# State-space layer with FFN: B rows spread by DMA with the C rows, and other orders on the engines

**Trace summary.** How to read it: one execution, slowest core, us unless ns; L and a number is a source line. 1 busy time by engine, 2 the same in 40 slices (tenths; PEclk the granted TensorE clock), 3 DMA queues, 4 the chain that set the end, 5 groups by cost and what they waited for, 6 DMA issues and landing times.

```text
span 580.7 us, 6001 instructions
## 1 busy us (share of the span) xinstructions
PE 515.5 (89%) x1734; PEld 190.2 (33%) x1734; DVE 489.4 (84%) x249; ACT 483.0 (83%) x702; POOL 398.5 (69%) x174
## 2 busy tenths in 40 slices
PE   6868659889999999999999999999999999978975
PEld 3433213323333333333232333333333323322333
DVE  4537898979999999999999999998999999998610
ACT  3456787989999999999999999999999989876753
POOL 2106576767778687977777777868797878877730
PEclk9998798989999999999999999999999999999997
DMA  3136671817264553728091826355462818151000
GB/s 106 40 86 157 161 180 26 197 32 178 77 154 109 122 150 89 183 55 217 21 220 33 202 71 163 110 126 146 93 170 56 198 24 206 34 129 53 1 24 21
DMA packets 30527, 64.19 MB, mean 111 GB/s; under 512 B 6296, under 2 KB 8096, under 8 KB 30496
## 3 DMA queue, kind: packets, MB, share of 16 engines
q1 hardware_dynamic: 30496, 63.82, 44.4%
HBM read 9.27 MB, written 4.19 MB: 23 GB/s over the span
## 4 chain that ended last, share of the span: by engine, by line
PE 55%; ACT 15%; issue 13%; DVE 8%; POOL 4%; SPq 3%; DMA 1%; POOLq 0%; DVEq 0%
PE y_ps L701 8%; PE side L684 8%; PE side L660 7%; ACT decay L347 6%; PE side L726 5%; PE side L736 4%; SPq L209 3%; DVE state L579 3%; ACT L407 3%; ACT L347 3%; POOL state L288 3%; PE side L678 3%; DVE driven L568 2%; PE side L652 2%; PE side L708 2%
## 5 line engine op out<-in xcount | busy, mean ns | idle before, releaser
L288 POOL TENSOR_TENSOR state<-state,C_rep 128x2048 f32<-128x2048 f32 (+1 forms) x68 | 291.0, 4281 | 35.3 <-DVE state L579 35.3
L579 DVE TENSOR_TENSOR_SCAN state<-decay,driven 128x2048 f32<-128x2048 f32 (+1 forms) x68 | 283.2, 4165 | 3.2 <-ACT decay L347 1.9
L568 DVE SCALAR_TENSOR_TENSOR driven<-side,consts,rep 128x2048 f32<-128x2048 f32 (+1 forms) x68 | 151.7, 2231 | 22.7 <-PE side L684 16.6
L347 ACT ACTIVATE decay<-rep,neg_a 128x510 f32<-128x510 f32 (+1 forms) x272 | 166.2, 683 | 0.2
L726 PE MATMUL side<-x2r,w1c 128*128 128x512 f32 (+1 forms) x136 | 69.0, 613 | 27.3 <-ACT hid L407 18.8
L684 PE MATMUL side<-u,consts 128*128 128x512 f32 (+1 forms) x136 | 69.2, 591 | 4.1 <-DVE driven L568 4.1
L701 PE MATMUL y_ps<-state,gather 128*32 128x512 f32 (+1 forms) x544 | 65.9, 580 | 0.2 <-POOL state L288 0.2
L755 PE MATMUL side<-hid,w2c 128*128 128x512 f32 (+1 forms) x136 | 58.8, 577 | 0.0
L294 POOL TENSOR_TENSOR x2r<-x,rstd_b 128x512 f32<-128x512 f32 (+1 forms) x17 | 20.7, 1217 | 55.1 <-ACT rstd_b L399 55.1
L407 ACT ACTIVATE hid<-side,bias 128x512 f32<-128x512 f32 (+1 forms) x68 | 43.2, 660 | 17.0 <-PE side L726 16.8
L281 POOL TENSOR_TENSOR drive_in<-relu_pre,soft_pre 128x512 f32<-128x512 f32 (+1 forms) x17 | 20.5, 1205 | 53.0 <-ACT soft_pre L379 53.0
(11 more groups left out here) (113 smaller groups left out, 643.3 us busy)
## 6 DMA issues: line engine op xcount, KB each, us to landing
rep<-drive_in SPq DMA_DIRECT2D x240, 128.0 KB, 2.4
C_rep<-c_sb SPq DMA_DIRECT2D x60, 256.0 KB, 4.7
xf<-xT SPq DMA_DIRECT2D x15, 256.0 KB, 3.5
xb<-xT SPq DMA_DIRECT2D x15, 256.0 KB, 4.1
outT<-ob SPq DMA_DIRECT2D x15, 256.0 KB, 2.7
rep<-drive_in SPq DMA_DIRECT2D x32, 64.0 KB, 2.0
C_rep<-c_sb SPq DMA_DIRECT2D x8, 128.0 KB, 2.7
consts<-cols SPq DMA_DIRECT2D x1, 512.0 KB, 4.0
```

The costliest lines, as they stand in the source:

```text
L288: g.tensor_tensor(h, h, wide(C_rep[:, c % 2, i], c).unsqueeze(1).broadcast_to([P, JS, width(c)]), ALU.mult).then_inc(s_gate, 1)
L347: last = a.activation(starts(groups(decay[:, n % DECAYS], c)[:, j]), starts(wide(rep[:, c % 2, j], c)), ACT.Exp, scale=neg_a[:, JS * i + j ...
L568: v.scalar_tensor_tensor(groups(driven, c), wide(side[0], c).unsqueeze(1).broadcast_to([P, JS, width(c)]), col("bB")[:, i:i + 1], rep[:, c ...
L579: v.tensor_tensor_scan(state[:, n % STATES, 0:size], decay[:, n % DECAYS, 0:size], driven[:, 0:size], 0.0, ALU.mult, ALU.add).then_inc(s_s ...
```

**Starting point.**

- measured, median of 3 (lowest to highest): 581.84 us (581.73 to 582.51)
- the profiled execution: its own time, its span: 582.53 us, 580.7 us
- TensorE matmul busy: 515.5 us (89%)
- VectorE busy: 489.4 us (84%)
- ScalarE busy: 483.0 us (83%)
- GpSimd busy: 398.5 us (69%)
- hardware DMA queue: 63.82 MB, 44.4% of 16 engines
- chain of waits: TensorE 55%, ScalarE 15%, issue 13%, VectorE 8%, GpSimd 4%

**Reference program.**

```python
# x: (32, 256, 128) float32; D = 128 channels, N = 16 states
xn = _layernorm(x)
u = silu(conv3(xn, conv_w))                      # along the 256 tokens
BC = u @ W_bc + b_bc                             # (.., 32): B and C
Bcoeff, Ccoeff = jnp.split(BC, 2, axis=-1)
A = -jnp.exp(A_log)                              # (D, N)
dt = softplus((u @ W_dt + b_dt) @ W_dtp + b_dtp)
# h[t] = exp(dt[t] * A) * h[t-1] + B[t] * dt[t] * xn[t], per channel and state
# y[t] = sum over states of C[t] * h[t]
x = x + y + xn * Dcoeff
# FFN on layernormed x: layer_norm, w1 (ternary), gelu, layer_norm, w2 (ternary)
x = x + ffn(_layernorm(x))
```

**Change tried.** B and C rows come out of one matmul (`fill_BC`: 64 rows of B and 64 of C, each of the 32 rows four times) instead of one for C and four for B. ScalarE copies both to `bc_sb`, and DMA writes each unit's B rows to the 128 partitions of `B_rep`, as it did with C. `drive` is now a product of two SBUF operands, `B_rep` and `rep`, written to PSUM; it read `side[0]` in PSUM, a bias column and `rep`. `side[0]` is handed to other matmuls, and the banks and the waits of all small matmuls are dealt out anew. The orders of steps on TensorE, VectorE, ScalarE, GpSimd and the DMA queue are other ones. Some setup tiles share memory with working tiles, and the constants are 512 columns shorter.

```diff
 JS = P // LANES
 UNITS = 4
 PER = NSTATE // UNITS
+ROWS = P // (2 * UNITS)
 HID = 512
 HC = HID // P
 DECAYS = 4
 STATES = 3
 EPS = 1e-5
 RINT = 1.5 * 2.0 ** 23
-FIRST_BANK = (2, 1, 2, 1)
+FIRST_BANK = (0, 1, 2, 0)
 
 
...
 COLS = {}
 _at = 0
 for _name, _n in (("conv", 3), ("D", 1), ("bdtp", 1), ("g1", 1), ("lb1", 1), ("b1", HC), ("g2", HC),
-                  ("lb2", HC), ("b2", 1), ("bB", UNITS), ("bC", 1), ("Alog", UNITS * JS),
-                  ("wC", P), ("wB", UNITS * P), ("w1T", HID), ("w2T", HID)):
+                  ("lb2", HC), ("b2", 1), ("bBC", 1), ("Alog", UNITS * JS),
+                  ("wBC", P), ("w1T", HID), ("w2T", HID)):
     COLS[_name] = (_at, _n)
     _at += _n
 NCOLS = _at
...
@@ -118,7 +114,8 @@
         soft_pre = sb("soft_pre", [P, CHUNK])
         drive_in = sb("drive_in", [P, 2 * CHUNK])
         rep = sb("rep", [P, 2, JS, 2 * CHUNK])
-        c_sb = sb("c_sb", [P, 2, CHUNK])
+        bc_sb = sb("bc_sb", [P, 2, CHUNK])
+        B_rep = sb("B_rep", [P, 2, UNITS, CHUNK])
         C_rep = sb("C_rep", [P, 2, UNITS, CHUNK])
...
         ob = sb("ob", [P, 2, CHUNK])
 
 
+        w_raw = hid[:, 2:4, :]
+        w2g = hid_sq[:, 3, :].rearrange("p (k d) -> p k d", k=HC)
+        diag = x2[:, 0, :].rearrange("p (n d) -> p n d", n=4)
+        ones, avg_h = t1[:, 0:P], t1[:, P:2 * P]
+        dtw = var_t[0:8, 0:2 * P + 1]
         wtmp = hid[:, 0:2, :]
         wq = hid_sq[:, 0:2, :]
         w1g = hid_sq[:, 2, :]
...
@@ -209,13 +212,21 @@
                         sp.dma_start(rep[LANES * n:LANES * (n + 1), c % 2, j, 0:2 * width(c)],
                                      drive_in[LANES * j:LANES * (j + 1), 0:2 * width(c)]).then_inc(s_rep[j], 16)
 
+            def spread_B(c):
+                sp.wait_ge(s_c, c + 1)
+                wait(sp, s_drive, UNITS * (c - 1))
+                for i in range(UNITS):
+                    rows = wide(bc_sb[ROWS * i:ROWS * (i + 1), c % 2], c)
+                    sp.dma_start(wide(B_rep[:, c % 2, i], c),
+                                 rows.unsqueeze(1).broadcast_to([ROWS, P // ROWS, width(c)])).then_inc(s_B[c % 2][i], 16)
+
             def spread_C(c):
                 sp.wait_ge(s_c, c + 1)
                 wait(sp, s_gate, UNITS * (c - 1))
                 for i in range(UNITS):
-                    rows = wide(c_sb[LANES * i:LANES * (i + 1), c % 2], c)
+                    rows = wide(bc_sb[P // 2 + ROWS * i:P // 2 + ROWS * (i + 1), c % 2], c)
                     sp.dma_start(wide(C_rep[:, c % 2, i], c),
-                                 rows.unsqueeze(1).broadcast_to([LANES, PER, width(c)])).then_inc(s_C[c % 2][i], 16)
+                                 rows.unsqueeze(1).broadcast_to([ROWS, P // ROWS, width(c)])).then_inc(s_C[c % 2][i], 16)
 
             def store(c):
...
+            sp.dma_start(consts[:, :], cols[:, 0:FIRST_COLS]).then_inc(s_consts, 16)
+            sp.dma_start(w_raw, cols[:, FIRST_COLS:].rearrange("p (a n) -> p a n", a=2)).then_inc(s_weights, 16)
             load_front(1)
-            for s in range(-3, n_chunks + 5):
-                if live(s - 5):
-                    store(s - 5)
+            for s in range(-3, n_chunks + 4):
+                if live(s):
+                    spread_C(s)
+                    load_back(s)
+                if live(s - 4):
+                    store(s - 4)
                 if 2 <= s + 3 <= LAST:
                     load_front(s + 3)
-                if live(s):
-                    spread_C(s)
-                if live(s - 1):
-                    load_back(s - 1)
                 if live(s + 1):
+                    spread_B(s + 1)
                     replicate(s + 1)
             for q in (0, 1):
...
-            for s in range(-2, n_chunks + 3):
+            for s in range(-1, n_chunks + 4):
+                if live(s - 4):
+                    result(s - 4)
+                if live(s + 1):
+                    front_scale(s + 1)
+                if live(s - 1):
+                    gate(s - 1, 1)
+                if live(s - 2):
+                    back_scale(s - 2)
                 if live(s - 1):
                     gate(s - 1, 2)
                     gate(s - 1, 3)
+                if live(s - 2):
+                    result_base(s - 2)
                 if live(s + 1):
                     time_step(s + 1)
-                if live(s - 3):
-                    result(s - 3)
                 if live(s):
                     gate(s, 0)
-                if live(s - 1):
-                    back_scale(s - 1)
-                if live(s + 2):
-                    front_scale(s + 2)
-                if live(s):
-                    gate(s, 1)
-                if live(s - 2):
-                    result_base(s - 2)
...
@@ -352,18 +363,19 @@
             def front_square(c):
                 act.wait_ge(s_cen, c + 1)
                 wait(act, s_var, c)
-                a.activation(wide(sq_f, c), wide(side[2], c), ACT.Square).then_inc(s_sq, 1)
+                a.activation(wide(sq_f, c), wide(side[0], c), ACT.Square).then_inc(s_sq, 1)
...
                 act.wait_ge(s_var, c + 1)
                 wait(act, s_xr, c)
-                a.activation(wide(rstd_f, c), wide(side[2], c), ACT.Ln, bias=eps_f[:, 0:1]).then_inc(s_lnf, 1)
+                a.activation(wide(rstd_f, c), wide(side[0], c), ACT.Ln, bias=eps_f[:, 0:1]).then_inc(s_lnf, 1)
...
-                wait(act, s_B, UNITS * (c - 1))
+                wait(act, s_pre, c - 1)
+                wait(act, s_cps, c - 1)
                 a.activation(wide(u[:, c % 2], c), wide(side[2], c), ACT.Silu).then_inc(s_u, 1)
 
             def softplus(c):
@@ -371,29 +383,30 @@
                     act.wait_ge(s_dve, SETUP_PRE)
...
+                a.activation(wide(relu_pre, c), wide(side[2], c), ACT.Relu, bias=b_pre[:, 0:1])
+                a.activation(wide(soft_pre, c), wide(side[2], c), ACT.Abs, bias=b_pre[:, 0:1]).then_inc(s_abs, 1)
                 act.wait_ge(s_abs, c + 1)
                 a.activation(wide(soft_pre, c), wide(soft_pre, c), ACT.Exp, scale=-1.0).then_inc(s_exp, 1)
                 act.wait_ge(s_exp, c + 1)
                 a.activation(wide(soft_pre, c), wide(soft_pre, c), ACT.Ln, bias=1.0).then_inc(s_ln, 1)
...
-            def copy_C(c):
+            def copy_BC(c):
                 act.wait_ge(s_cps, c + 1)
                 for i in range(UNITS):
+                    wait(act, s_B[c % 2][i], 16 * (c // 2))
                     wait(act, s_C[c % 2][i], 16 * (c // 2))
-                a.activation(wide(c_sb[:, c % 2], c), wide(side[2], c), ACT.Identity,
-                             bias=col("bC")).then_inc(s_c, 1)
+                a.activation(wide(bc_sb[:, c % 2], c), wide(side[0], c), ACT.Identity,
+                             bias=col("bBC")).then_inc(s_c, 1)
 
             def back_square(c):
                 act.wait_ge(s_cen2, c + 1)
...
             for s in range(-2, n_chunks + 2):
-                if live(s + 1):
-                    copy_C(s + 1)
+                if live(s):
+                    decays(s, 1)
+                if live(s + 2):
+                    front_square(s + 2)
                 if live(s - 2):
                     mean_square(s - 2)
-                if live(s - 1):
-                    back_square(s - 1)
-                if live(s):
-                    decays(s, 2)
-                if live(s + 2):
-                    front_square(s + 2)
-                if live(s - 1):
-                    back_rstd(s - 1)
                 if live(s + 2):
                     front_rstd(s + 2)
-                if live(s):
-                    decays(s, 3)
+                if live(s - 1):
+                    back_square(s - 1)
+                if live(s):
+                    decays(s, 2)
+                if live(s - 1):
+                    back_rstd(s - 1)
                 if live(s - 2):
                     tail_rstd(s - 2)
+                if live(s):
+                    decays(s, 3)
                 if live(s + 2):
                     silu(s + 2)
                 if live(s + 1):
...
                 if live(s - 1):
                     squares(s - 1)
                 if live(s + 2):
+                    copy_BC(s + 2)
                     softplus(s + 2)
                 if live(s - 1):
                     copy_sums(s - 1)
-                if live(s + 1):
-                    decays(s + 1, 1)
...
             def drive(c, i):
                 n = UNITS * c + i
-                dve.wait_ge(s_B, n + 1)
+                dve.wait_ge(s_B[c % 2][i], half(c))
                 if i == 0:
                     for j in range(JS):
                         dve.wait_ge(s_rep[j], 16 * PER * (c + 1))
                 wait(dve, s_scan, n)
-                v.scalar_tensor_tensor(groups(driven, c),
-                                       wide(side[0], c).unsqueeze(1).broadcast_to([P, JS, width(c)]),
-                                       col("bB")[:, i:i + 1], rep[:, c % 2, :, width(c):2 * width(c)],
```

(166 more changed lines are left out.)

21 lines of the change are left out of this document (5 added, 16 removed).

**Effect.** New time over old: 1.4012, so slower.

The changed kernel takes 813.99 us (median of 4, 813.1 to 814.91) beside 581.79 us for the kernel before in the same comparison. The ratio is 1.4012, with a 95% interval of 1.3945 to 1.4078. It is slower by 40%; 620 us had been forecast, and 650 us was the upper end of the range.

What follows compares the result with a forecast made beforehand. GpSimd's 24.66 us and four drives of 2.36 us, taking turns, were to bound a chunk at 34.1 us, 2.7 more than now; over 15 chunks 40 us, total 622 us. Predicted 620 us, between 562 and 650, slower at 0.70.

Steps and rivals of the forecast that it cites:

- the limit moves from TensorE to VectorE, at about 30 us a chunk, if nothing else comes in: Middle of the run: four spreading matmuls leave TensorE, so VectorE's four scans and four drives set about 30 us a chunk.
- the 27 us forecast: TensorE's time a chunk: 30.12 us busy, less 3.4 us for four spreading matmuls at about 0.86 us a pair.
- the other side: Counter-case: turns cost little in long products, VectorE's 30 us sets the period, 15 chunks save 1.4 us each; faster: 0.27.
- a VectorE product of two SBUF operands and a GpSimd product take turns: Drive against GpSimd products: inferred from one setup overlap, where 1,024 columns took 1.22 us and 0.6 us was excess.
- GpSimd's work and the drives, in turns, need 24.66 + 4 x 2.36 = 34.1 us a chunk, and the total is 622 us: Chunk period: GpSimd's time plus four drives, 2.7 us more than now; over 15 chunks 40 us.
- drives stuck behind gates may add more: Drives waiting on VectorE for GpSimd gates of 4.54 us: a possible further loss, given no size.

**Why the prediction was wrong in size, and right in cause and direction.**

**The main cause.** The changed drive reads both operands from SBUF. While a GpSimd product runs, such a drive stands still, and a GpSimd product stands still while the drive runs. Each scan (the recurrence of one unit, on VectorE) releases two instructions: the gate of its unit (GpSimd's product of the states with C, 4.5 us) and the drive of the next unit (VectorE's product of B with dt*x). The gate starts about 0.03 us earlier and holds the drive up until it ends. So the drive takes 6.64 us instead of 2.36 us, four times a chunk, and drive and scan are a serial chain on VectorE: the period goes from 31.40 to 46.80 us, and 15 periods of it would make 231 of the 232 us lost (814 against 582 us). With the changed kernel's drive reading one operand from PSUM, which leaves B out, the kernel took 575.09 us; with only the two SBUF operands put into the kernel before, also without B, it took 697.13 us; and the changed kernel with one wait more, that lets the next drive go ahead of the gate, took 610.4 us.

**Step: the limit moves from TensorE to VectorE, at about 30 us a chunk, if nothing else comes in.** Four spreading matmuls less did bring TensorE down from 30.12 us a period, near the 27 us forecast: to 26.5 us at a granted clock of 1.00 and 28.1 us at 0.95, read in the changed kernel with one operand of the drive in PSUM. The 30 us did not come: two of its periods were 30.97 and 31.82 us, and the whole kernel gained 0.94% against the 3.6% that the 561 us of the other side stood for. Before one VectorE product (`drive_in`) VectorE idled 1.43 and 1.99 us in them, waiting for the centering matmul of the next chunk. Which of the new orders makes it late was not tried.

**Step: a VectorE product of two SBUF operands and a GpSimd product take turns.** Right. It was read from a single overlap in the setup of the kernel before, 0.6 us of excess in a product of 1.22 us, and it held at full size in the long products. The Trainium skill, SBUF — State Buffer, section Who interferes with whom, says that such a VectorE instruction contends with a GpSimd instruction that reads SBUF. The same page of the Trainium skill, section Summary: rules for kernel authors, says that the second of the two to issue blocks fully until the first finishes. The trace agrees with both: the drive ends 2.16 us behind the end of the gate, about its length without a gate (2.30 us). The Trainium skill's remark, in the section Who interferes with whom, that issue order decides who blocks agrees as well: where, in the kernel before with two SBUF operands, the drive started 0.18 us before the gate, the drive took 2.37 us and the gate 6.57 us.

**Step: GpSimd's work and the drives, in turns, need 24.66 + 4 x 2.36 = 34.1 us a chunk, and the total is 622 us.** This is the step that failed. The sum is the least that work in turns can take, and it was used as the period. It holds only if GpSimd has a product ready whenever VectorE runs a scan. It had none: a gate needs the scan of its own unit, so it becomes ready at the very moment at which the next drive does. During the scan that follows, GpSimd has only short products to do, and it stands idle 254.9 us in all before its gates. The chain is then scan 4.4, gate 4.5, drive 2.2 us, one behind the other, four times a chunk; that is 44.4 of the 46.8 us, and short VectorE products and gaps are the rest. The floor was right as a floor: with the gate held back behind the next drive the periods were 34.07 and 34.10 us. That kernel took 610.4 us instead of 622 us, and its trace shows where the 12 us are. From the first scan of the second chunk to the first scan of the last one it took 501.5 us (469.0 in the kernel before), 32.5 us more instead of 40, because the periods near both ends are shorter (29.0 us the first). The rest of the run took 107.1 us instead of 111.7.

**Step: drives stuck behind gates may add more.** This was said without a price, and it was the main term, 12.7 us a chunk (46.8 less 34.1) against the 2.7 us that were priced. The timeline of the kernel before had such pairs (VectorE, then GpSimd):

```profile
248.75 2.36 DVE L568 SCALAR_TENSOR_TENSOR driven<-side,consts,rep 128x2048 f32<-128x2048 f32 x1 [0.69 <-PE side L684]
...
256.98 2.35 DVE L568 SCALAR_TENSOR_TENSOR driven<-side,consts,rep 128x2048 f32<-128x2048 f32 x1
```

```profile
248.15 4.57 POOL L288 TENSOR_TENSOR state<-state,C_rep 128x2048 f32<-128x2048 f32 x1 [2.17 <-DVE state L579]
...
256.83 4.53 POOL L288 TENSOR_TENSOR state<-state,C_rep 128x2048 f32<-128x2048 f32 x1
```

Two of the four drives of a chunk started 0.60 and 0.15 us behind a gate, with 4.0 and 4.4 us of it left. If these drives had to wait for their gates, that alone would be 8 us of waiting a chunk, an estimate from these rows, where 2.7 were charged. In the changed kernel gate and drive start together all four times.

**What the rest of the change did.** New orders, banks and B transfers together cost nothing on balance, since with one operand of the drive in PSUM the changed kernel took 575 us. But the loss is larger among them: two SBUF operands cost 117 us in the kernel before and 239 us in the changed one (814 less 575). In the old orders GpSimd is at times late with other work, and then the drive goes first, two times out of four in a period of 37.17 us. Where all four gates were ahead, a period took 46.02 us in the old orders too. In the steady stretch of the changed kernel the gate is ahead every time, and the median drive is 6.64 us. That the orders, and not another part of the change, put the gates ahead is argued from the traces; no run changed the orders alone.

**TensorE's clock.** The granted clock fell to 0.80 in a period of the changed kernel, where TensorE was busy for 32.15 of 46.80 us, between its levels of 1.2 and 2.4 GHz. It isn't the cause of the loss: the chain of waits of the changed kernel has 1% of TensorE, and the kernel before with two SBUF operands lost time in a period with a granted clock of 1.00 (37.17 us instead of 31.40). With one operand of the drive in PSUM the clock was 1.00 and 0.95 in the two periods, and 0.95 with the gate behind the next drive.

**What to carry to other kernels.**

Before a VectorE operand moves from PSUM to SBUF, count the SBUF operands of the instruction, and see what GpSimd runs at that moment; a second one can turn two engines that overlap into one queue. The sum of what takes turns is a floor and not a forecast: ask which semaphore makes both ready, since two instructions released by the same one can collide every time, as here. If the second operand must stay, let the short instruction go first and put the long one beside work with one SBUF operand; here one added wait was worth 204 us of 814, though at 610.4 us the kernel was still slower than before the change.

**What the runs showed of the hardware that was not expected.**

A wait for the other engine's SBUF reads is counted as busy time. The profile's page gave VectorE 92% while about 17 us of each 46.8 were standstill, and the chain of waits gave VectorE 3%, GpSimd 37% and "issue" 55%. What gives it away is one form with several durations: the drive of the kernel before with two SBUF operands took from 2.30 to 6.68 us at the same size, and the short GpSimd products took 1.28 or 3.31 us.

It goes both ways, and a GpSimd instruction with a single SBUF tensor is held up as well: adding a constant column to 512 elements took 3.60 us in the changed kernel and 1.56 us before. With GpSimd out of the way, the drive of the changed kernel took 2.30 us for 2,048 elements with two SBUF operands, and also 2.30 us with one of them in PSUM; the drive of the kernel before, which adds a bias as well, took 2.36 us.
